# Two-layer transformer kernel: attention scores from two fp32r parts in the two row halves of the array

### What is the reference?

```python
# layer 0, t = cond (16 x 64)
h = rmsnorm(x) * g1(t) + b1(t)
q, k, v = (h @ W.T split in 16 heads of 16 for W in (Wq, Wk, Wv))
p = softmax(q @ k.T / 4);  a = x + (p @ v) @ Wo.T
u = rmsnorm(a) * g2(t) + b2(t)
x = x + a + (silu(u @ gate.T) * (u @ hid.T)) @ out.T
# layer 1
q, k, v = heads of x
s = where(mask, -inf, q @ k.T * 0.25);  p = softmax(s)
o = rmsnorm((p @ v) @ Wo.T) * rms_scale
x = x + o * (1 + scale(silu(t))) + shift(silu(t))
```

### What does the change do?

Queries and keys are split into two fp32r parts instead of three bf16 parts. Two heads now lie under each other in the stack: one in rows 0 to 63, the other from row 64 on, and their matmuls alternate between the two row halves, each half writing to its own PSUM bank. Both banks of a kind are filled in one slot, so the next slot waits for both to be emptied. The mid parts (ScalarE) and third parts (GpSimd) go; the negated maxima have two parts. The high part of q and of k is written to DRAM twice, each in fp32. Constant rows of the stack come by DMA, not by memset; the masks are made one and two steps later on VectorE; the turn of the maxima of the first half goes from slot 5 to slot 4 in late steps, the turn of the result rows from slot 1 to slot 4, and the store of the result behind the last read of the stack.

```diff
-        stack = [sb(f"stack{i}", [P, 2, H, T], BF16) for i in range(2)]
+        stack = [sb(f"stack{i}", [P, 2, PAIRS, T], F32R) for i in range(2)]
+HEAD_ROWS = ((slice(0, 64), slice(64, END_SHIFT)), (slice(0, 64), slice(64, END_SHIFT + 1)))   # END_SHIFT = 114
 # TensorE, scores_for_max (layer 0; scores is alike with s2ps and exp_done)
-                for qh in range(TC):
-                    u = 2 * g + qh
-                    after(pe, s1_free, UNITS * n + u - 1)
-                    bank = s1ps[u % 2]
-                    for i in range(2):
-                        h = 2 * g + i
-                        last = mm(bank[:, T * i:T * (i + 1)], qst[par][0:PARTS, h, P * qh:P * (qh + 1)],
-                                  kst[par][0:PARTS, h, :], start=st.L["B1"] == 0, stop=True,
-                                  skip_group_check=True)
-                    last.then_inc(s1_full, 1)
+                after(pe, s1_free, UNITS * n + 2 * g)
+                for qh in range(TC):
+                    for c, r in enumerate(HEAD_ROWS[layer]):
+                        last = mm(s1ps[c][:, T * qh:T * (qh + 1)], qst[par][r, g, P * qh:P * (qh + 1)],
+                                  kst[par][r, g, :], start=layer == 0, stop=True, skip_group_check=True)
+                        if qh == TC - 1:
+                            last.then_inc(s1_full, 1)
 # layer 1, short path: two slots' heads at once, in the even slots
+                    for i in range(2):
+                        for qh in range(TC):
+                            for c, r in enumerate(HEAD_ROWS[1]):
+                                at = P * (2 * i + qh)
+                                last = mm(s1ps[c][:, at:at + P], qst[par][r, g + i, P * qh:P * (qh + 1)],
+                                          kst[par][r, g + i, P:T], start=True, stop=True, skip_group_check=True)
 # VectorE
-            def qk_split(st, use, parts, hi_at, high, mid):
+            def qk_split(st, use, parts, high):
...
-                after(dve, k_low if use == "Q" else q_low, n if use == "Q" else n + 1)
-                v.tensor_tensor(flat(rest[:, :, :]), bank[:, :], hi, ALU.subtract).then_inc(free, 1)
+                after(dve, high, st.n(2) + 1)
+                v.tensor_tensor(flat(parts[:, 1, :, :]), bank[:, :], flat(parts[:, 0, :, :]).bitcast(F32),
+                                ALU.subtract).then_inc(free, 1)
 # ScalarE: middle() goes; GpSimd: low_q() goes, shift_split has two operations for four
 # SyncE
-                for c in range(FC):
-                    dst = bass.AP(scr[par].tensor, (6 * DH * c + row) * 8 * T,
-                                  [[T, P], [DH * 8 * T, 3], [1, T]])
-                    sp.dma_start(dst, parts[:, :, c, :]).then_inc(written, 16)
+            def write_high(par, parts, first, stride, written):
+                for c in range(FC):
+                    sp.dma_start(bass.AP(scr[par].tensor, (first + stride * c) * PAIRS * T,
+                                         [[T, P], [DH * PAIRS * T, 2], [1, T]]),
+                                 parts[:, 0, c, :].bitcast(F32)[:, None, :].to_broadcast([P, 2, T])).then_inc(written, 16)
+            def write_low(par, parts, first, stride, written):
+                sp.dma_start(bass.AP(scr[par].tensor, first * PAIRS * T, [[T, P], [stride * PAIRS * T, 2], [1, T]]),
+                             parts[:, 1, :, :].bitcast(F32)).then_inc(written, 16)
             def read_stack(par, piece):
...
+                sp.dma_start(qst[par][FIRST_ROW:END_SHIFT, first:first + pairs, :].rearrange("r i t -> r (i t)")
+                             .bitcast(F32),
+                             bass.AP(scr[par].tensor, first * T, [[line, Q_ROWS], [1, pairs * T]]))\
+                  .then_inc(stack_loaded[piece], 16)
 # steps, late ones
-                    if g == 5 and L["B1"] is not None and st.s0 >= SPARE:
+                    if g == 4 and L["B1"] is not None and st.s0 >= SPARE:
                         shift_transpose(st, 0)
```

More of the change, by code:

```diff
@@ L146, in bank_uses @@
             uses.append("ms")
-        if g == 5 and L["B1"] is not None:
+        if g == sh0_slot(s) and L["B1"] is not None:
             uses.append("sh0")
+        if g == 4 and L["R"] is not None:
+            uses.append("bcR")
         if g == 7 and L["N"] == 0:
@@ L211, in value_halves, with weight_columns @@
     return key_halves(st.L["V"], st.full)
-def exp_slot(layer, full, g, kh):
-    return g if key_halves(layer, full) == (1,) else (2 * g + kh) % E_RING
+def weight_columns(layer, full, h, kh):
+    if key_halves(layer, full) == (1,):
+        return 2 * (h // 4) + h % 2, T * ((h // 2) % 2)
+    return h % E_RING, T * kh
 def after(eng, sem, count):
@@ L310, in build @@
         rstd = sb("rstd", [P, 4], F32)
-        nmax = sb("nmax", [P, 2, TC, 8], F32)
+        nmax = sb("nmax", [P, 2, TC, 2, 4], F32)
         units = sb("units", [P, 8], F32)
[L313 to L316, removed]
+        nparts = sb("nparts", [P, TC, 2, 2, 4], F32R)
+        rows = sb("rows", [P, T], F32R)
+        nT = rows[0:16, :]
         mask_row = rows[32:33, :]
@@ L333, in build @@
         work = [pb("work0"), pb("work1"), acc]
-        scr = [nc.dram_tensor(f"scr{i}", (2, 6 * DH, 8 * T), BF16, kind="Internal").ap() for i in range(2)]
+        scr = [nc.dram_tensor(f"scr{i}", (Q_ROWS + K_ROWS, PAIRS * T), F32, kind="Internal").ap() for i in range(2)]
         x_loaded, xt_loaded = sem("x_loaded"), sem("xt_loaded")
@@ L453, in _ @@
             load_x(0)
+            sp.wait_ge(rows_set, 2)
+            for i in range(2):
+                for first, k in ((0, Q_PARTS), (Q_ROWS - 2, 2)):
+                    sp.dma_start(bass.AP(scr[i].tensor, first * PAIRS * T, [[T, k * PAIRS], [1, T]]),
+                                 rows[0:k, None, :].to_broadcast([k, PAIRS, T]).bitcast(F32)).then_inc(stack_consts, 16)
+                for side, first, end, at in ((qst, 0, 1, 64), (qst, 1, 16, 1), (qst, END_SHIFT, END_SHIFT + 1, 64),
+                                             (kst, 0, 1, 0), (kst, 1, 16, 65), (kst, PARTS_END, END_SHIFT, 64)):
+                    k = end - first
+                    sp.dma_start(side[i][first:end, :, :].bitcast(F32),
+                                 rows[at:at + k, None, :].to_broadcast([k, PAIRS, T]).bitcast(F32))\
+                      .then_inc(stack_consts, 16)
             sp.wait_ge(x_loaded, 16)
@@ L505, in step @@
                 rows_scaled = held(n_x)
-                scratch_read = held(48 * (n_a - 1))
-                a_split = held(n_a + 1)
-                a_written = held(32 * (n_a + 1))
+                scratch_read, loaded_last = held(32 * (n_a - 1)), held(32 * n_a)
+                a_high = held(n_a + 1)
+                all_written = held(48 * (n_a + 1))
+                a_low = {}
+                if L["A"] is not None:
+                    for use in ("Q", "K"):
+                        b, k = st.bank(use)
+                        a_low[use] = (work_free[b], held(k + 1))
                 heads_used = [held(UNITS * n_b2 + 8), held(UNITS * n_b2 + 16)]
@@ L521, in rows_in @@
                     after(sp, *rows_made[half_])
[L522 to L523 removed]
+                    for c, first in enumerate((FIRST_SHIFT, PARTS_END)):
+                        sp.dma_start(qst[par if half_ else 1 - par][first:first + 2, 4 * half_:4 * half_ + 4, :]
+                                     .bitcast(F32), rows[8 * c:8 * c + 8, :].bitcast(F32)).then_inc(shift_loaded[half_], 16)
                 def load_swap(slot):
@@ L546, in step, with query_out @@
                 load_swap(4)
+                def query_out():
+                    for piece in range(3):
+                        after(sp, stack_loaded[piece], scratch_read)
+                    after(sp, q_high, a_high)
+                    write_high(par, qp, Q_PARTS, 4 * DH, q_written)
+                    after(sp, *a_low["Q"])
+                    write_low(par, qp, Q_PARTS + 2 * DH, DH, q_written)
+                if L["A"] == 1:
+                    query_out()
                 if L["B2"] is not None:
                     rows_in(1)
+                if L["A"] == 0:
+                    query_out()
                 if L["A"] is not None:
-                    for piece in range(3):
[L551 to L557, removed]
+                    after(sp, k_high, a_high)
+                    write_high(par, kp, Q_ROWS + DH, 2 * DH, k_written)
+                    after(sp, *a_low["K"])
+                    write_low(par, kp, Q_ROWS, 5 * DH, k_written)
+                    if st.s0 == FIRST + 1:
+                        sp.wait_ge(stack_consts, 16 * 16)
+                    after(sp, q_written, all_written)
+                    after(sp, k_written, all_written)
+                    for piece in range(3):
+                        after(sp, stack_loaded[piece], loaded_last)
                     if L["B2"] is not None:
@@ L574, in step @@
                     read_stack(par, 2)
+                if L["R"] is not None:
```

(112 more changed lines are left out.)

215 lines of the change are left out of this document (93 added, 122 removed).

### What did one profiled run look like?

One profiled execution on the slowest core, in us unless ns is written; L12 is line 12 of the kernel. 1 busy time (PEld: TensorE's weight loads), 2 busy tenths in 40 slices (PEclk: granted clock), 3 DMA queues, 4 the chain that ended last, 5 costly groups with the idle time before them and its releaser, 6 DMA issues. The chain is left out here.

```text
span 933.5 us, 24088 instructions
## 1 busy us (share of the span) xinstructions
PE 864.2 (93%) x7882; PEld 721.6 (77%) x7882; DVE 597.9 (64%) x1259; ACT 521.9 (56%) x1110; POOL 413.5 (44%) x625
## 2 busy tenths in 40 slices
PE   7688899999999999999999999999998898998974
PEld 4455688888888988888888888888887767676742
DVE  3766566566666675666756666546556777778762
ACT  2356646546555565565654655545545666666653
POOL 2764344443444434434443453543533454545422
PEclk9789999999999999999999999999999999999999
DMA  5764424322233233322342224223324766767631
GB/s 168 196 162 115 109 70 91 93 69 64 77 89 76 68 74 83 91 58 68 74 103 72 47 81 94 58 69 82 69 70 108 169 175 170 182 167 182 168 93 37
DMA packets 93775, 95.49 MB, mean 102 GB/s; under 512 B 8240, under 2 KB 74576, under 8 KB 93712
## 3 DMA queue, kind: packets, MB, share of 16 engines
q1 hardware_dynamic: 93712, 94.69, 41.0%
HBM read 64.50 MB, written 29.36 MB: 101 GB/s over the span
## 5 line engine op out<-in xcount | busy, mean ns | idle before, releaser
L1224 ACT ACTIVATE E<-s2ps 128x512 f32<-128x512 f32 x384 | 214.2, 596 | 177.9 <-PE s2ps L680 119.4
L999 DVE TENSOR_REDUCE nmax<-s1ps 128x2 f32<-128x512 f32 x256 | 163.7, 682 | 30.1 <-PE s1ps L657 29.9
L1114 DVE SCALAR_TENSOR_TENSOR th<-th,work 128x256 f32<-128x256 f32 x128 | 53.7, 420 | 161.3 <-ACT th L1242 161.3
L588 PE MATMUL work<-xch,Gh 128*128 128x256 f32 x512 | 152.3, 297 | 0.2
L1547 POOL TENSOR_TENSOR hl<-hf,hh 128x256 fp32r<-128x256 f32 x128 | 97.2, 759 | 110.7 <-PE acc L590 66.7
L589 PE MATMUL work<-xcl,Gh 128*128 128x256 f32 x512 | 144.9, 283 | 0.0
L590 PE MATMUL work<-xch,Gl 128*128 128x256 f32 x512 | 144.7, 283 | 0.0
L680 PE MATMUL s2ps<-stack 100*128 100x256 bf16 x768 | 127.5, 274 | 13.0 <-DMA stack<-rows 10.4
L588 PEld LDWEIGHTS work<-xch,Gh 128*128 128x128 f32 x512 | 97.5, 191 | 8.9 <-issue 7.1
L696 PE MATMUL pvps<-E,vaug 128*17 128x256 f32 x1536 | 95.6, 382 | 2.8 <-ACT E L1224 2.2
L589 PEld LDWEIGHTS work<-xcl,Gh 128*128 128x128 f32 x512 | 97.9, 191 | 0.0
(11 more groups left out here) (149 smaller groups left out, 2052.5 us busy)
## 6 DMA issues: line engine op xcount, KB each, us to landing
scr<-qp SPq DMA_DIRECT2D x64, 192.0 KB, 2.3
scr<-kp SPq DMA_DIRECT2D x64, 192.0 KB, 2.3
stack<-scr SPq DMA_DIRECT2D x64, 192.0 KB, 3.1
stack<-scr SPq DMA_DIRECT2D x96, 128.0 KB, 3.3
stack<-scr SPq DMA_DIRECT2D x32, 384.0 KB, 4.5
stack<-scr SPq DMA_DIRECT2D x32, 256.0 KB, 5.2
xt<-x_rows SPq DMA_DIRECT2D x16, 256.0 KB, 4.5
X<-xT SPq DMA_DIRECT2D x16, 256.0 KB, 4.6
```

The source lines that it names most:

```text
L588: mm(out, lh, rh, start=first, stop=False, skip_group_check=True)
L999: v.tensor_reduce(nmax[:, g // 4, qh, 2 * (g % 4):2 * (g % 4) + 2], s1ps[u % 2][:, :].rearrange("p (h t) -> p h t", h=2), AX_X, ALU.max, n ...
L1114: v.scalar_tensor_tensor(th[:, i % 2, :], th[:, i % 2, :], 1.0, bank[:, 0:T], ALU.add, ALU.mult).then_inc(silu_ready, 1)
L1224: a.activation(E[:, exp_slot(st.L["B2"], st.full, g, kh), :], s2ps[g % 2 if short else u % 2][:, :], ACT.Exp, scale=SCORE_SCALE).then_inc( ...
```

### What were the times without the change?

| what | value |
|---|---|
| time, median of 3 runs (lowest, highest) | 939.35 us (938.66, 940.41) |
| profiled execution's own time, its span | 935.35 us, 933.5 us |
| PE busy | 864.2 us (93%), 7882 matmuls |
| VectorE, ScalarE, GpSimd busy | 597.9, 521.9, 413.5 us |
| bytes moved by DMA | 95.49 MB, mean 102 GB/s |
| from 750 to 800 us (layer 1): PE, VectorE, ScalarE busy; DMA share | 45.84, 38.95, 32.60 of 50 us; 0.70 |
| from 0 to 50 us (start): PE busy, granted clock | 37.36 of 50 us, 0.83 |
| PE waiting at line 680 for the DMA stack<-rows | 10.4 us, 11 times, from 700 to 900 us |
| GpSimd kp<-rest,kp, one (32 of them; qp alike) | 1164 ns |
| VectorE nmax<-s1ps of 512 columns, one | 681 to 682 ns |

### What was expected?

TensorE was taken to bound layer 0, several things layer 1. Gains of 18 us in layer 0, 8 and 5 in layer 1 less part for DMA, and 3 at the start made about 31 us: 908 us, range 880 to 942.

### Did it help?

The kernel now needs 1.2% more time.

The kernel became slower: 951.87 us (median of four runs, 947.57 to 953.37) against 939.69 us, ratio of the means 1.0123, 95% interval 1.0088 to 1.0158. That is clear of noise, but inside the 2% within which the forecast's classes count two times as the same. The profiled execution after took 953.37 us, its span is 951.5 us; that of before has a span of 933.5 us. The profiles thus differ by 18.0 us and the medians by 12.2 us: the profiled execution of before was one of its quickest, that of after one of its slowest.

A forecast was written before the change was run, and what follows sets the result against it.

The forecast's parts named there:

- Matmuls in different row halves run side by side: Layer 0 scores: the halves overlap at the fp32r pace, so four pairs cost 4 x 0.12 = 0.48 us.
- Changing the tiling costs 0.09 us going in and 0.09 coming out, so a slot falls from 0.80 to 0.66 us, 1.1 us a step, 18 us in layer 0: Layer 0 scores: charge taken from the step into column tiles (0.21 instead of 0.12 us); without it 41 us gained.
- Layer 1 gains 8 us by pairing and 5 us by the earlier turn of the maxima: Layer 1: pairing saves about 0.5 us a step; the earlier turn attacks 10.4 us of waiting for stack<-rows.
- DMA bytes grow and take part of the gain: Layer 1: DMA bytes per step grow by a third, which takes back part of the gain; no time given.
- The start gains 3 us: Start: a projection's chain loses a ScalarE copy and a 1.16 us GpSimd subtraction; with the later masks, about 3 us.
- The named way to a slower kernel, loads of the halves that don't overlap: Layer 0 scores: fp32r weight loads don't overlap, 1.14 us a slot, 44 us more, about 975 us; slower had chance 0.24.

### Why was the prediction wrong?

The forecast was 908 us, 880 to 942, faster with a chance of 0.70; measured were 951.9 us, slower by 1.2%, which at 2% counts as the same, and that had a chance of 0.06.

The main cause of the measured outcome lies at the two ends of the program, where the forecast saw no cost. At the start, sixteen transfers of constants for the score stack are issued on SyncE's queue ahead of the loads of the second sequence, whose row load goes out at 22.30 instead of 14.74 us. With the same transfers, but those loads ahead of the second half of the constants, the first values matmuls came 5.7 us earlier, the profiled span was 5.6 us shorter, and the slowdown fell from 1.23% to 0.76%, though the two intervals overlap a little. In the drain, TensorE's granted clock fell to half after it had idled 1.53 us for the exponentials; with matmuls without use put into such waits the clock held, the last stretch took 51.9 instead of 59.5 us, and the slowdown fell to 0.64%. With both edits it is 0.25%. What is left is a start still 5 us late at the third sequence and a drain 3.5 us longer, against some 6 us that layer 0 gains and 2 us that layer 1 loses.

The distance to the forecast has more than these two causes. Between the profiled executions the kernel lost 18 us where the forecast gained 31, and the 49 us fall on four terms alike: the start (13 us), layer 0 (12), layer 1 (12) and the drain (12).

Point by point:

- **"Matmuls in different row halves run side by side": right.** Two matmuls in different halves start 3 to 4 ns apart and the next two 0.12 us later; with all scores of layer 0 taken from one half, single ones start 0.12 us apart. Four pairs thus take 4 x 0.12 = 0.48 us, as forecast. The Trainium skill, "TensorEngine Tiling (Array Packing)", section Key Properties, says that different tiles can load weights and multiply in parallel; these starts agree.
- **"Changing the tiling costs 0.09 us going in and 0.09 coming out, so a slot falls from 0.80 to 0.66 us, 1.1 us a step, 18 us in layer 0": this term was sized wrong.** A change costs about 0.19 us each way, because not one step but two are long: 0.21 and 0.22 us into the halves, 0.21 and 0.22 us out of them, where full-array neighbours follow after 0.12. The 0.67 us measured from the first score matmul to the first full-array one agree with the forecast's 0.66 by luck: that stretch holds one long step of either change, and the other two lie outside it. From the last full-array matmul ahead to the second behind, a slot went from 1.13 to only 1.09 us. The transpose of the maxima, now fp32, also comes on top (two of them 0.31 to 0.32 us to the next matmul, 0.20 to 0.21 before, though a long step into the halves is in it). A step takes 37.70 us instead of 38.22 (ten steps each), 0.51 us less, under half of the forecast's 1.1, and by the point where layer 0 is nearly done 6.2 us of lateness were given back. With scores over the full height, which change no tiling, every step was 0.12 us. The same page says that changing the tiling mode drains the engine. The long steps, 0.21 and 0.22 us with halves and 0.12 without them, agree.
- **"Layer 1 gains 8 us by pairing and 5 us by the earlier turn of the maxima": wrong.** The wait for the maxima's rows did go (9.4 us from 730 to 885 us), but a wait for VectorE's division took its place (8.7 us in that window), and a step of layer 1 takes 15.42 us instead of 15.25 (eight steps each, from 753.27 and 748.60 us). The pairing gains nothing in the first scores there: eight 128-column matmuls take 0.50 us, two groups of four took 0.46 to 0.48 before, because a pair of fp32r matmuls of that width starts every 0.11 us where a single bf16 one started every 0.055 to 0.056. From the start of layer 1's steady part to the drain the kernel lost 2 us.
- **"DMA bytes grow and take part of the gain": not seen.** In layer 1, 229 GB/s instead of 174 moved at a DMA share of 0.73 instead of 0.70, and no DMA stands among TensorE's waits of that stretch.
- **"The start gains 3 us": the step that failed worst.** The projection's chain is shorter, but the forecast counted only work taken off the chain and not the sixteen issues put ahead of a load in the same queue, though the change was known to lay the constant rows by DMA: the kernel was 10.1 us late at the third sequence.
- **The drain was left out of the sum.** It cost 11.6 us. There TensorE waits 1.53 us for the exponentials where it waited 0.74. ScalarE makes the result rows right ahead of them (1.02 us, moved there by the change) and then the exponentials of both banks, which are filled together; which of the two weighs more is not shown. Whether the wait lets the clock fall differs between executions. With the score matmuls of layer 0 in another order, the drain, whose code is the same, has the same wait and took 52.2 us at full clock up to 912 us. The Trainium skill, "TensorE: Matmul & The Clock Gate", section What's actually happening, says of the warm-up at a kernel's start that it varies from run to run of the same kernel; these two executions differ in that way at a fall of the clock late in the kernel.
- **The named way to a slower kernel, loads of the halves that don't overlap, did not happen:** it would have shown as slots of about 1.14 us from the first score matmul to the first full-array one, which is what the scores from one half took (344.49 to 345.63 us). The 975 us named with it do not follow from the forecast's own terms: 44 us instead of the gain of 18 give 970.

What stays open: whether the wait alone, or also the kind of matmuls ahead of it, lets the clock fall in the drain; where the 3.5 to 4 us of the drain come from that stay when the clock holds; and why the start is still about 4 us late with the loads put ahead. The lower clock from 50 to 100 us (0.77 with the loads ahead, 0.93 before) and a longer wait for the maxima (14.5 us instead of 9.2) go with that, but no run held the clock up there.

### What carries over to other kernels?

Constants that are laid down by DMA cost their place in the queue: count the issues that stand ahead of the first loads, here 0.8 to 0.9 us each, and put them behind what the first stage waits for. Price a change of the array's tiling by the whole stretch from the last full-array matmul ahead to the second behind, here about 0.38 us more for going in and coming out together, and against the matmuls that it replaces: row halves were worth 1.15 us a step against the same fp32r matmuls at full height, and 0.51 us against the bf16 matmuls that they replaced. In a drain with little work, look at the granted clock before anything else: in some executions a longer wait there cost several times its own length.

### What did the runs show of the hardware?

- Two fp32r matmuls (256 columns) in different row halves start 3 to 7 ns apart and the next two 0.11 to 0.12 us later; in one half single ones follow after 0.12 us, as over the full height.
- Going into row halves and coming out of them takes two long steps each, 0.21 and 0.22 us instead of 0.12. They stay when a single half is used and are gone when the same matmuls use the full height.
- The order of four matmuls on two row halves does not matter: alternating and in turn, the two groups of a slot took 0.35 or 0.34 and 0.32 or 0.33 us.
- The same drain code, with the same wait of 1.5 us, ran at a granted clock of 0.50 soon after that wait in one execution (59.5 us) and at 1.00 for its first 20 us in another (52.2 us).
